# A graph layer's edge gather: 16 own slots a tile about the middle of its edges, with four shared slots

**Profiler page.** The page is one execution under the profiler, slowest core; times in us unless marked ns, Lnnn a source line. Parts: engine busy times, 40 slices in busy tenths (PEclk is TensorE's granted clock), DMA queues, the critical chain, the costliest instruction groups (busy, mean ns, idle before and its releaser), DMA issues.

```text
span 1141.9 us, 17705 instructions
## 1 busy us (share of the span) xinstructions
PE 980.2 (86%) x6234; PEld 627.9 (55%) x6234; DVE 349.8 (31%) x847; ACT 254.3 (22%) x512; POOL 834.8 (73%) x861
## 2 busy tenths in 40 slices
PE   2478988978989989889889889889889889889887
PEld 1144655755655655546556546546547547547556
DVE  4323323323223223222322322332332233232232
ACT  1122222222212212212212212212212122122222
POOL 6777777777777777777777777777777777777740
PEclk9889989999889989889899989899999899899999
DMA  7978787787787787787787777777787877877840
GB/s 221 307 230 237 212 245 233 214 246 231 212 243 226 224 243 220 221 238 218 230 243 219 229 242 218 234 233 214 241 234 211 245 228 211 249 228 215 240 143 19
DMA packets 89797, 255.48 MB, mean 224 GB/s; under 512 B 18679, under 2 KB 21160, under 8 KB 89744
## 3 DMA queue, kind: packets, MB, share of 16 engines
q0 software_dynamic: 68096, 223.01, 66.8%
q1 hardware_dynamic: 21680, 32.22, 8.5%
HBM read 242.34 MB, written 13.62 MB: 224 GB/s over the span
## 4 chain that ended last, share of the span: by engine, by line
POOL 58%; issue 21%; PE 13%; DMA 6%; DVE 1%; POOLq 0%; SPq 0%; ACT 0%; DVEq 0%; ACTq 0%
POOL raw L394 58%; PE hp L912 6%; PE acc L940 5%; DMA raw<-in_x_dram,idx 5%; PE y L928 1%; DMA late<-in_L_gnn_W_dram 1%; DMA xt<-in_dst_dram 1%; DMA rowdst<-in_dst_dram,rowidx 0%; PE tables L865 0%; POOLq L223 0%; PE tables L851 0%; DVE moments L768 0%; DVE late L764 0%; SPq L355 0%; DVE raw L632 0%
## 5 line engine op out<-in xcount | busy, mean ns | idle before, releaser
L394 POOL DMA_INDIRECT raw<-in_x_dram,idx x850 | 830.9, 978 | 260.9 <-issue 253.0
L940 PE MATMUL acc<-raw,onehot 128*32 128x512 f32 x2300 | 321.6, 643 | 128.6 <-DMA raw<-in_x_dram,idx 122.0
L912 PE MATMUL hp<-rstT_hi,w_hi 128*128 128x250 f32 x800 | 243.5, 304 | 4.0 <-DVE rstT_lo L744 4.0
L912 PE MATMUL hp<-rstT_lo,w_hi 128*128 128x250 f32 x800 | 240.2, 300 | 0.0
L912 PE MATMUL hp<-rstT_hi,w_lo 128*128 128x250 f32 x800 | 239.1, 299 | 0.0
L940 PEld LDWEIGHTS acc<-raw,onehot 128*32 128x32 f32 x2300 | 58.3, 111 | 248.6 <-DMA raw<-in_x_dram,idx 147.3
L912 PEld LDWEIGHTS hp<-rstT_lo,w_hi 128*128 128x128 f32 x800 | 168.4, 210 | 20.1 <-issue 20.1
L912 PEld LDWEIGHTS hp<-rstT_hi,w_lo 128*128 128x128 f32 x800 | 166.7, 208 | 20.1 <-issue 20.1
L912 PEld LDWEIGHTS hp<-rstT_hi,w_hi 128*128 128x128 f32 x800 | 167.8, 210 | 5.2 <-DVE rstT_lo L744 4.3
L506 ACT ACTIVATE late<-hp,b1c 128x250 f32<-128x250 f32 x200 | 83.0, 467 | 382.2 <-PE hp L912 382.2
L928 PE MATMUL y<-w_hi,hT_hi 128*125 128x512 f32 x400 | 164.5, 411 | 0.0
(11 more groups left out here) (69 smaller groups left out, 367.3 us busy)
## 6 DMA issues: line engine op xcount, KB each, us to landing
raw<-in_x_dram,idx POOLq DMA_INDIRECT x850, 3.8
xt<-in_x_dram SPq DMA_DIRECT2D x50, 224.0 KB
out_dram<-late SPq DMA_DIRECT2D x50, 224.0 KB
late<-in_L_gnn_W_dram SPq DMA_DIRECT2D x7, 512.0 KB, 6.6
xt<-in_x_dram SPq DMA_DIRECT2D x50, 26.0 KB
out_dram<-late SPq DMA_DIRECT2D x50, 26.0 KB
win<-pad_src SPq DMA_DIRECT2D x52, 8.5 KB
win<-pad_dst SPq DMA_DIRECT2D x52, 8.5 KB
```

Of the source, the lines that this page charges most:

```text
L394: pool.indirect_dma_start(out=raw[:, i, k, :], out_offset=None, in_=table[:, :], in_offset=bass.IndirectOffsetOnAxis(ap=idx[:, slot, k:k + ...
L912: mm = pe.matmul(hp[jp % 2][:, jj, :], w1[a][:, c, j * P:(j + 1) * P], rstT[b][:, half, c, :], start=(c == 0 and term == 0), stop=(c == TC ...
L940: mm = pe.matmul(acc[i][q * QN:(q + 1) * QN, :], onehot[:, i, AT[q] + k - FIRST[q], :], raw[:, i, k, :], start=(k == FIRST[q]), stop=(k == ...
```

**Timings so far.**

| what | before |
|---|---|
| time, median of 3 (us) | 1142.06 (1140.03 to 1143.2) |
| the profiled execution's own time (us) | 1143.88 |
| its span (us) | 1141.9 |
| mean granted TensorE clock, share of full | 0.934 |
| TensorE (PE) busy (us) | 980.2 |
| VectorE (DVE) busy (us) | 349.8 |
| ScalarE (ACT) busy (us) | 254.3 |
| GpSimd (POOL) busy (us) | 834.8 |
| DMA packets | 89,797 |
| bytes moved (MB) | 255.48 |

**Task.**

```python
def layer(feat, W1, b1, W2, b2, eps, src, dst):
    msgs = feat[src]                                       # 100000 x 512
    neigh = segment_sum(msgs, dst, num_segments=6250)
    rst = (1.0 + eps[0]) * feat + neigh
    h = maximum(rst @ W1 + b1, 0.0)                        # 512 -> 1024
    h = h @ W2 + b2                                        # 1024 -> 512
    return h + feat

def reference(x, src, dst, W1, b1, W2, b2, eps):
    return layernorm(x + layer(x, W1, b1, W2, b2, eps, src, dst), axis=-1)
```

**Modification.** A tile's own window is 16 slots, laid so that its middle is the middle of the tile's edges. Edges that stick out in front of or behind the window are gathered in four more slots of 128 rows: one for the fronts and one for the backs of tiles 0 to 24, and the same for tiles 25 to 49. They are gathered once, after the own slots of tile 1, and stay in SBUF; every tile's sums take in the front and the back slot of its half with one product each, so that a tile has 24 products. Which edges these slots hold is worked out by a scan over the tiles and two products of TensorE; their `src` and `dst` are fetched by four indirect DMAs of 8 bytes a partition. `src` and `dst` are kept as pairs in one array in DRAM, written from SBUF, so that a window is one load in place of two. The layers' products are spread otherwise over the steps.

```diff
-SLOTS = 17
+SLOTS = 16
...
-LAST = (4, 8, 12, 16)
+LAST = (4, 8, 12, 15)
...
+FRONT = -1
+BACK = SLOTS
+HALF = TILES // 2
+SHARED = 4
+MARGIN = 16
+SCAN = MARGIN + HALF + 1
...
+BATCHES = ((0, 3, 7, 11), (4, 8, 12, 13), (1, 5, 9, 14), (2, 6, 10, 15))
+SUMS = (((0, 0), (1, 3), (2, 7), (3, 11), (0, 3), (1, 7), (2, 11), (3, BACK)),
+        ((0, 4), (1, 4), (2, 8), (3, 12), (0, FRONT), (1, 8), (2, 12), (3, 13)),
+        ((0, 1), (1, 5), (2, 9), (3, 14)),
+        ((0, 2), (1, 6), (2, 10), (3, 15)))
...
-L1_SHARE = (0, 34, 34, 28, 0, 0, 0, 0)
-L2_SHARE = (0, 0, 0, 0, 12, 16, 17, 3)
+assert (sorted(qk for b in SUMS for qk in b if qk[1] not in (FRONT, BACK))
+        == [(q, k) for q in range(QUARTERS) for k in range(FIRST[q], LAST[q] + 1)])
+
+L1_SHARE = (0, 24, 34, 34, 4, 0, 0, 0)
+L2_SHARE = (0, 0, 0, 0, 6, 12, 17, 13)
...
-ROWS_AFTER = 5
+ROWS_AFTER = 7
+PAIRS_AFTER = 2
...
-    one_src = nc.dram_tensor("one_src", (TILES + AHEAD, WIN), I32, kind="Internal").ap()
-    one_dst = nc.dram_tensor("one_dst", (TILES + AHEAD, WIN), I32, kind="Internal").ap()
-    pad_src = nc.dram_tensor("pad_src", (E + WIN,), I32, kind="Internal").ap()
-    pad_dst = nc.dram_tensor("pad_dst", (E + WIN,), I32, kind="Internal").ap()
+    one_pair = nc.dram_tensor("one_pair", (TILES + AHEAD, 2 * WIN), I32, kind="Internal").ap()
+    pairs = nc.dram_tensor("pairs", (E + WIN, 2), I32, kind="Internal").ap()
...
-            for edges, padded in ((src, pad_src), (dst, pad_dst)):
-                sp.dma_start(padded[0:E].rearrange("(a j) -> a j", a=16),
-                             edges.rearrange("(a j) -> a j", a=16)).then_inc(s_pad, 16)
...
+            sp.wait_ge(s_dst, 64)
             for q in range(2):
                 load_weights(q)
+            sp.wait_ge(s_pairs, 2)
+            sp.dma_start(pairs[0:E, :].rearrange("(b q j) s -> q b (j s)", b=BLK, q=RP),
+                         both.rearrange("p (b c) -> p b c", b=BLK)).then_inc(s_pad, 16)
+            sp.wait_ge(s_beyond, 2)
+            sp.dma_start(pairs[E:E + WIN, :].rearrange("(k p) s -> k (p s)", p=P),
+                         beyond[:, :, :].rearrange("k p s -> k (p s)")).then_inc(s_pad, 16)
             sp.wait_ge(s_rowdst, 32)
...
-                    s_rows, d_rows = window_of(t)
-                    sp.dma_start(win[0:SLOTS, slot, 0, :], s_rows).then_inc(s_win[slot], 16)
-                    sp.dma_start(win[0:SLOTS, slot, 1, :], d_rows).then_inc(s_win[slot], 16)
+                    sp.dma_start(win[0:SLOTS, slot, :], window_of(t)).then_inc(s_win[slot], 16)
...
+                return pairs[bass.ds(at, WIN), :].rearrange("(k p) s -> k (p s)", p=P)
...
+            sp.wait_ge(s_pad, 32)
+            sp.wait_ge(s_start, 1)
+            sp.dma_start(win[0:SLOTS, 1, :], window_of_edges(1)).then_inc(s_win[1], 16)
...
+                            if type(T) is int and T == 1 and b == PAIRS_AFTER:
+                                pool.wait_ge(s_edge_shared, 1)
+                                for c in range(SHARED):
+                                    pool.indirect_dma_start(
+                                        out=pair_shared[:, c, :], out_offset=None, in_=pairs[:, :],
+                                        in_offset=bass.IndirectOffsetOnAxis(ap=edge_shared[:, c:c + 1], axis=0)
+                                        ).then_inc(s_pair_shared, 16)
                             for k in BATCHES[b]:
                                 gather(table, i, k, (res + i) % 4, s_gather[i][b])
+                        if type(T) is int and T == 1:
+                            pool.wait_ge(s_pair_shared, 16 * SHARED)
+                            for c in range(SHARED):
+                                pool.indirect_dma_start(
+                                    out=shared[:, c, :], out_offset=None, in_=table[:, :],
+                                    in_offset=bass.IndirectOffsetOnAxis(ap=pair_shared[:, c, 0:1], axis=0)
+                                    ).then_inc(s_shared[c // 2], 16)
...
+            def one_hots_shared(T, slot):
+                dve.wait_ge(s_place_shared, SHARED)
+                shape = [P, 2, QN]
+                dve.tensor_tensor(onehot_shared[:, slot, :, :],
+                                  iota_row[:, :].rearrange("p (q n) -> p q n", n=QN)[:, 0:QUARTERS:QUARTERS - 1, :],
+                                  place_shared[:, bass.ds(T, 1), :].rearrange("p t s -> p (t s)").unsqueeze(2).to_broadcast(shape),
+                                  ALU.is_equal).then_inc(s_hot_shared, 1)
...
+            dve.wait_ge(s_src, 16)
+            dve.tensor_copy(beside[:, :, :, 0], srci).then_inc(s_pairs, 1)
+            dve.tensor_copy(beside[:, :, :, 1], dsti[:, :, 0:ROW]).then_inc(s_pairs, 1)
...
+            link(dve.scalar_tensor_tensor(out=firstf[:, 1:TILES], in0=bound_of(QUARTERS, TILES - 1), scalar=-float(WIN),
+                                          in1=bound_of(2 * QUARTERS, TILES - 1), op0=ALU.add, op1=ALU.add))
+            dve.tensor_scalar(start[0:1, 1:TILES], firstf[:, 1:TILES], 0.5, 0.0, ALU.mult,
+                              ALU.max).then_inc(s_start, 1)
+            dve.wait_ge(s_start, 1)
...
+            over(dve.tensor_copy(origin[:, :, 0, 0:HALF], bound_of(0, TILES).rearrange(of_half, h=2)))
+            over(dve.tensor_scalar(origin[:, :, 1, 0:HALF], firstf.rearrange(of_half, h=2), float(WIN), None, ALU.add))
+            for n, by in enumerate((1, 2, 4, 8, 16)):
+                a, b = scan[n % 2], scan[1 - n % 2]
+                over(dve.tensor_tensor(b[:, :, :, MARGIN:SCAN], a[:, :, :, MARGIN:SCAN],
+                                       a[:, :, :, MARGIN - by:SCAN - by], ALU.add))
+            over(dve.tensor_tensor(shift_at[:, :, :, 1:HALF + 2], origin, scan[1][:, :, :, MARGIN:SCAN], ALU.subtract))
+            over(dve.tensor_tensor(jump.rearrange(by_chunk, h=2, s=2), shift_at[:, :, :, 1:HALF + 2],
+                                   shift_at[:, :, :, 0:HALF + 1], ALU.subtract))
+            assert steps[0] == SHARED_ROWS
...
+            def find_shared_edges():
+                count = SHARED * (HALF + 1)
+                dve.wait_ge(s_over_pe, 1)
+                over(dve.tensor_scalar(passed, y[0][:, 0:count], iota_col[:, 0:1], None, ALU.is_le))
+                over(dve.tensor_tensor(jumped, passed, y[1][:, 0:count], ALU.mult))
+                over(dve.tensor_reduce(dst_shared[:, :], jumped.rearrange("p (c t) -> p c t", c=SHARED), AX.X, ALU.add))
+                dve.tensor_scalar(edge_shared[:, :], dst_shared[:, :], iota_col[:, 0:1], None,
+                                  ALU.add).then_inc(s_edge_shared, 1)
+
+            def place_shared_edges():
+                dve.wait_ge(s_edge_shared, 1)
+                dve.wait_ge(s_pair_shared, 16 * SHARED)
+                dve.tensor_scalar(dst_shared[:, :], pair_shared[:, :, 1], far[:, 0:1], None,
+                                  ALU.add).then_inc(s_dst_shared, 1)
+                dve.wait_ge(s_dst_shared, 1)
+                for c in range(SHARED):
+                    tiles = slice(0, HALF) if c < 2 else slice(HALF, TILES + AHEAD)
+                    dve.tensor_scalar(place_shared[:, tiles, c % 2], first_node[:, tiles], dst_shared[:, c:c + 1], -1.0,
+                                      ALU.subtract, ALU.mult).then_inc(s_place_shared, 1)
...
+            def add(i, slot, half, q, k, pairs_of_tile):
+                of_q = [qk for qk in pairs_of_tile if qk[0] == q]
+                if k in (FRONT, BACK):
+                    side = 0 if k == FRONT else 1
+                    hot, rows = onehot_shared[:, slot, side, :], shared[:, 2 * half + side, :]
+                else:
+                    hot, rows = onehot[:, i, AT[q] + k - FIRST[q], :], raw[:, i, k, :]
+                return pe.matmul(acc[i][q * QN:(q + 1) * QN, :], hot, rows,
+                                 start=((q, k) == of_q[0]), stop=((q, k) == of_q[-1]))
...
+                pe.wait_ge(s_shared[0], 32)
+                for T in range(2):
+                    sums_of_shared(T)
+                rst_T(0, 0, True)
...
+                        pe.wait_ge(s_hot_shared, T + 1)
+                        pe.wait_ge(s_rst, T - 1)
+                        if halves[i] == 1:
+                            pe.wait_ge(s_shared[1], 32)
```

More of the change, by code:

```diff
@@ L169, in build @@
         s_start0 = sem("s_start0")
+        s_bound = sem("s_bound")
         s_start = sem("s_start")
+        s_over = sem("s_over")
+        s_over_pe = sem("s_over_pe")
+        s_edge_shared = sem("s_edge_shared")
+        s_pair_shared = sem("s_pair_shared")
+        s_dst_shared = sem("s_dst_shared")
+        s_place_shared = sem("s_place_shared")
+        s_hot_shared = sem("s_hot_shared")
+        s_shared = [sem(f"s_shared{h}") for h in range(2)]
+        s_whole = sem("s_whole")
+        s_first_win = sem("s_first_win")
         s_flag = sem("s_flag")
@@ L247, in _ @@
             for s, edges in enumerate((src, dst)):
[L248 to L251, removed]
```

(74 more changed lines are left out.)

260 lines of the change are left out of this document (158 added, 102 removed), and 3 rows, old and new, of the table SUMS.

**Outcome.** Change in run time: -4.1%.

The changed kernel takes 1094.3 us (median of 4 runs, 1091.93 to 1097.57) against 1141.05 us for the kernel before in the same rounds. The ratio is 0.959, with a 95% interval of 0.9554 to 0.9626: 4.1% less time, (1 - 0.959) x 1142 = 46.8 us. The profiled execution took 1097.57 us, with a span of 1095.6 us and a mean granted clock of 0.957.

A forecast was written before the change was run, and what follows sets the result against it. GpSimd's gathers were taken to bound the kernel nearly end to end: 1142.1 - 63.8 (one gather less a tile) + 10.2 (eight new gathers) = 1088.5 us, plus 1.5 us for a wait; predicted 1090 us, range 1079 to 1107 us.

The forecast's parts named there:

- GpSimd as the bound, by the number of its DMAs: Nearly end to end, GpSimd's gathers bound the kernel, each costing 1.275 us with issue, 21.7 us a tile of 17.
- The saving: One gather less in each of 50 tiles on GpSimd: 50 x 1.275 = 63.8 us off the path.
- Eight more DMAs at the start, 10.2 us: Four gathers of pairs and four of shared rows before tile 2 on GpSimd add 8 x 1.275 = 10.2 us.
- The longer preparation should hide behind the gathers of tiles 0 and 1: At the start, pairs to DRAM and the scan should hide behind those gathers; 1.5 us added for a wait.
- The tail, taken as unchanged: Behind the last gather a tail of 47 us is left; the sum holds no change for it.
- TensorE keeps up: Per group TensorE needs about 38 us against 40.8 of gathers, without clock loss; 0.04 slower, strongest way TensorE needing 43.6.

**Why the prediction was right, and which step of it missed.**

**What set the outcome.** The change takes one of 17 row gathers from each of 50 tiles, and GpSimd, which issues them one behind the other, is the engine that bounds the kernel. The kernel before with one gather less a tile, its product left out with it, and nothing else of the change took 0.9454 of its time, 62 us less. The rest of the change gives 15.5 us of that back, and 0.959 remains: 1094.3 us against a forecast of 1090 (1079 to 1107).

**GpSimd as the bound, by the number of its DMAs: right, and shown.** The forecast priced a gather at 1.275 us from its 978 ns and the issue time behind it. With an extra indirect DMA a tile that moves 1 KB in place of 262 KB, the changed kernel's tile went from 20.37 to 21.54 us and its time from 0.959 to 1.0069 of the kernel before. So what a gather costs here is the instruction, about 1.25 us, and hardly its bytes; whether fewer rows than 128 in it would cost less was not tried, and the two look-ups of 100 rows at the start were not shorter (1.00 and 1.21 us). From tile 2's first gather to the last one, no pause between two gathers was longer than 0.32 us, before and after: GpSimd never stood for rows, buffers or TensorE there.

**The saving: somewhat more than forecast.** From tile 2 to the last gather, 48 gathers less at 1.275 us would be 61.2 us; the traces show 65.9. A tile went from 21.76 to 20.37 us, 1.39 us and not 1.275. 48 gathers at their mean of 1.28 us in this stretch are 61.4 us; the other 4.6 us are the 767 gathers that are left in it, whose mean fell from 977 to 971 ns. Fewer of them are drawn out: by the timelines 67 of the 850 took over 1.1 us before, and 57 of the 800 after. What draws them out wasn't tried.

**Eight more DMAs at the start, 10.2 us: right.** Without the eight, the way from tile 1's first gather to tile 2's was 9.8 us shorter (22.1 in place of 31.9 us), tile 2's first gather came 11.0 us earlier and the time fell by 11.5 us.

**"The longer preparation should hide behind the gathers of tiles 0 and 1": this step failed.** The forecast allowed 1.5 us. Tile 1's first gather came at 39.60 us, where one gather less in tile 0 would have put it at 32.41 - 1.25 = 31.2 us: 8.4 us of hole. Some 2.5 us of it need no new preparation: the kernel before with 16 gathers a tile began tile 1 at 33.73 us, as GpSimd stood 4.3 us for the indices of tile 1's window. By this comparison the other 5.9 us are the new preparation's. In the changed kernel the load of `src` (13.1 us, to 125 rows) held VectorE until 17.3 us, and behind it the row indices, the look-up of `dst`, the bounds and the flag that chooses the kernel's way, which came at 34.9 us in place of 24.8. From the flag GpSimd needs another 4.6 us until tile 1's first gather, and they lie bare once the flag comes after the gathers of tile 0. A second transfer stood ready behind the first, the write of the pairs to DRAM: it took 14.6 and 15.0 us in two kernels that waited for it. Reordering VectorE's work, so that `src` no longer held the flag, brought next to nothing (0.9573, tile 1 at 38.93 us), as the pairs then held tile 1's window until 34.0 us; nor did it help to issue the pairs ahead of 1 MB of weights (0.9581). The two transfers cut into 112 and 13 rows, and nothing else, brought tile 1 to 32.76 us and the time to 0.9513, 8.8 us less. How much of that each of the two gave was not tried.

Before, the copies were made from DRAM to DRAM in 16 rows and with no work of VectorE ahead of them; they were issued by 10.1 us, and tile 1's window was not loaded before 27.0 us. The forecast named the pairs' way to DRAM and the scan, and gave none of the new transfers a duration. The trace of the kernel before held one of the same shape, the load of `dst`, 391 KB to 125 rows, in its chain:

```profile
1.55 6.62 DMA xt<-in_dst_dram
```

By its 6.6 us, an estimate for the pairs, twice the bytes, is 13 us, which is near the 14.6 and 15.0 measured. For `src`, as large as `dst`, it is 6.6 us and not 13.1; in the changed kernel that load was issued at 4.11 us behind the one of `dst`, which was in flight until 8.4 us, and how much of the 13.1 us is this company is not shown.

The Trainium skill, page "DMA: Bandwidth & Descriptors", section "Why a DMA increments its semaphore by 16 and not by 1", says that a DMA runs on the largest number of DMA engines, up to 16, that divides the size of the slowest dimension on both of its sides. Worked out by that rule, 125 rows use 5 engines, 112 rows 16 and 13 rows 13. The times agree in direction (6.0 in place of 14.6 us for the pairs); no trace here shows the engines of a transfer, and no other cut in two was tried.

**The tail, taken as unchanged: 4 us short.** From the last gather's start to the end it was 43.0 us before and 47.0 after. (The forecast read 47 us for the kernel before; that was from a gather at 1094.85 us, the fourth from the end, and the last one starts at 1098.94 us. The reading does not enter its sum.) With the products spread as before it was 43.6, at the same pace. Of the 4.0 us, 0.6 lie before the end of the last sums (7.9 us after the last gather's start, 7.3 before), 2.3 between them and the last first layer (7.9 us against 5.5), where 13 products of the second layer now stand in place of 3, and 1.0 in that first layer (13.83 us against 12.82); in the six other kernels of the same spread it took 12.99 to 13.64 us.

**TensorE keeps up: right, by little.** The forecast saw 38 us of need a group against 40.8 us of gathers, and no loss of clock. The granted clock from 100 to 1050 us rose from 0.94 to 0.97, with 879 in place of 846 us busy, and 48 tiles ran at GpSimd's pace. The whole kernel's products of the first layer took 690 us of TensorE in place of 723. But the slack is nearly used: the last 73 us of the chain are TensorE's, and in the kernel before with 16 gathers a tile TensorE was some 4 us late for the last batch, and the last first layer took 1.2 us longer, which made its tail 48.0 us.

**The sum.** Forecast: +9.2 us until tile 2 (eight DMAs more, two gathers less, 1.5 us of wait), -61.2 us until the last gather, 0 in the tail, together -52 us. The traces: +15.6, -65.9 and +4.0, together -46.3 us. The error in the start and that in the pace stand against each other, so it is partly luck that the total came closer than its parts.

**What to carry to other kernels.**

Where one engine issues one DMA behind another without a gap, count its instructions: taking one away pays its whole issue time, also if it moves almost nothing, and adding one cost the same here in every tile and at the start. A preparation hides behind other work only if its transfers do, and work taken away is also work that no longer hides it. Give each new transfer a duration from one of its own shape in the trace, add what stands in front of it, and look at the row count, as 125 rows and 112 + 13 rows differed by more than a factor of two here. When the bound moves down to within a few per cent of the next engine, expect the last stretch to belong to that one.

**What the runs showed of the hardware that was not expected.**

An indirect DMA of 128 rows occupied GpSimd for 945 to 978 ns on average, with 0.30 us until the next, for rows of 8 bytes and of 2 KB alike. The write of 781 KB from 125 partitions to DRAM took 14.6 and 15.0 us, with and without 1 MB of weights in front, and 6.0 us when cut into 112 and 13 rows (each counted from the small write issued 0.3 to 0.9 us behind its start).

TensorE's mean granted clock did not follow its busy share alone. From 100 to 1000 us it was 0.97 with 833 us busy in the changed kernel, and these are the kernel before and, below it, the changed one with a gather of 1 KB more a tile:

```profile
100.00:1000.00 900.00, 800.92 (x5129) 514.28 (x5129) 271.21 (x659) 199.97 (x414) 685.53 (x705) 0.94 0.78 230
100.00:1000.00 900.00, 796.09 (x5241) 498.51 (x5241) 280.40 (x707) 202.61 (x415) 683.39 (x712) 0.96 0.75 220
```

The columns are the stretch, its length, the busy us of TensorE, its weight loads, VectorE, ScalarE and GpSimd, then the granted clock (a mean over the stretch), the DMA share and GB/s. With nearly the same time busy, the changed kernel had the higher clock. What in it makes the difference is open.
